# Last stage: 548-column picks, and one head's product on VectorE from PSUM

## The diff under test

`pick` takes one operation of 548 columns per head instead of two. For that the last expert's score is written 36 times by a new TensorE matmul, `last_scores`, into the first 36 columns of bank 4p+3, right behind bank 4p+2 in one PSUM tensor; the dense and expert results move to columns 128 to 255 of that bank (`results`). `add_experts` therefore waits for the picks of the same tile in the current turn. Of the first tile (p = 0) the last head's picks stay in PSUM, over the scores, and VectorE multiplies them with the exponentials itself; GpSimd's product of that tile covers three heads. The diff, cut to its core:

```diff
-        bank = [ctx.enter_context(nc.psum_tensor(f"bank{n}", [P, 512], F32)) for n in range(8)]
+        banks = ctx.enter_context(nc.psum_tensor("banks", [P, 8 * 512], F32))
+        bank = [banks[:, n * 512:(n + 1) * 512] for n in range(8)]
...
+        def scores_of(p):
+            return banks[:, (4 * p + 2) * 512:(4 * p + 2) * 512 + WIDE]
+        def results(p):
+            return bank[4 * p + 3][:, P:P + D]
...
             def weigh(i, p):
                 pool.wait_ge(pp_ready, 2 * i + p + 1)
-                pool.wait_ge(picked_ready, 1 + 2 * i + p + 1)
-                pool.tensor_tensor(pp[p][:, :, :], pp[p][:, :, :], picked[p][:, :, :], ALU.mult).then_inc(weighed, 1)
+                if p == 0:
+                    pool.wait_ge(three_picked, i + 1)
+                else:
+                    pool.wait_ge(picked_ready, 1 + 2 * i + p + 1)
+                heads = slice(0, HP - 1 + p)
+                pool.tensor_tensor(pp[p][:, heads, :], pp[p][:, heads, :], picked[p][:, heads, :], ALU.mult).then_inc(weighed, 1)
...
             def silus(i, p):
                 act.wait_ge(norm_ready, 2 * i + p + 1)
                 act.wait_ge(weighed, 2 * i + p + 1)
+                if p == 0:
+                    act.wait_ge(picked_ready, 1 + 2 * i + 1)
...
             def scores(i, p):
                 pe.wait_ge(picked_ready, 1 + 2 * i - 2 + p + 1 if i is not FIRST else 1)
-                pe.matmul(bank[4 * p + 2][:, :], xt[p][:, :], down_t[:, :], start=True, stop=True).then_inc(score_mm, 1)
+                pe.matmul(bank[4 * p + 2][:, :], xt[p][:, :], down_t[:, :], start=True, stop=True)
+            def last_scores(p, first=False):
+                pe.matmul(bank[4 * p + 3][:, 0:SUMS], xt[p][:, :], down_t[:, PE_N - 1:PE_N].broadcast_to([P, SUMS]),
+                          start=first, stop=True, skip_group_check=True).then_inc(score_mm, 1)
             def down(i, p):
                 pe.wait_ge(h1_ready, 1 + 2 * i + p + 1)
-                pe.wait_ge(x4_ready, 1 + 2 * i - 2 + p + 1 if i is not FIRST else 1)
+                if i is not FIRST:
+                    pe.wait_ge(x4_ready, 1 + 2 * i - 2 + p + 1)
+                else:
+                    pe.wait_ge(picked_ready, 1 + p + 1)
                 for c in range(FC):
-                    pe.matmul(bank[4 * p + 3][:, 0:D], h1[p][:, c, :], w_down_t[:, c, :], start=c == 0, stop=False)
+                    pe.matmul(results(p), h1[p][:, c, :], w_down_t[:, c, :], start=c == 0, stop=False)
...
-            def add_experts(j, p):
+            def add_experts(j, p, more=True):
                 pe.wait_ge(wt_ready[p], 1 + j + 1)
+                if more:
+                    pe.wait_ge(picked_ready, 1 + 2 * j + 2 + p + 1)
                 for c in range(FC):
-                    ins = pe.matmul(bank[4 * p + 3][:, 0:D], w_t[p][:, c, :], up_e[:, c, :], start=False, stop=c == FC - 1)
+                    ins = pe.matmul(results(p), w_t[p][:, c, :], up_e[:, c, :], start=False, stop=c == FC - 1)
                 ins.then_inc(out_mm, 1)
...
                     if more:
                         scores(i + 1, p)
+                        last_scores(p)
                         up(i + 1, p)
...
             def pick(i, p):
-                got = bank[4 * p + 2]
...
-                for lo, hi, scores in ((DENSE, WIDE, got[:, PE_N - 1:PE_N].broadcast_to([P, SUMS])), (0, DENSE, got[:, :])):
-                    for h in range(HP):
-                        ins = dve.scalar_tensor_tensor(out=picked[p][:, h, lo:hi], in0=vv[p][:, h, lo:hi],
-                                                       scalar=best[p][:, h, TOP - 1:TOP], in1=scores,
-                                                       op0=ALU.is_ge, op1=ALU.mult)
+                for h in range(HP):
+                    own = p == 0 and h == HP - 1
+                    ins = dve.scalar_tensor_tensor(out=scores_of(p) if own else picked[p][:, h, :], in0=vv[p][:, h, 0:WIDE],
+                                                   scalar=best[p][:, h, TOP - 1:TOP], in1=scores_of(p),
+                                                   op0=ALU.is_ge, op1=ALU.mult)
+                    if own or p == 0 and h == HP - 2:
+                        ins.then_inc(own_picked if own else three_picked, 1)
+                if p == 0:
+                    dve.wait_ge(own_picked, i + 1)
+                    dve.wait_ge(pp_ready, 2 * i + 1)
+                    ins = dve.tensor_tensor(pp[0][:, HP - 1, :], pp[0][:, HP - 1, :], scores_of(0), ALU.mult)
                 ins.then_inc(picked_ready, 1)
```

More of the change, by code:

```diff
@@ L197, in program @@
         held, cleared = sem("held"), sem("cleared")
+        three_picked, own_picked = sem("three_picked"), sem("own_picked")
         consts, pool_steps, dve_steps, act_steps = sem("consts"), sem("pool_steps"), sem("dve_steps"), sem("act_steps")
@@ L1092, in _ @@
                 scores(FIRST, p)
-            for p in two:
-                up(FIRST, p)
             last_tokens_t(NB - 1)
             pe.wait_ge(xt3_ready, NB)
+            for p in two:
+                last_scores(p, first=True)
+                up(FIRST, p)
             turn(FIRST, None, True)
@@ L1112, in _ @@
             for p in two:
-                add_experts(NT // 2 - 1, p)
+                add_experts(NT // 2 - 1, p, more=False)
         @block.vector
@@ L1450, in result @@
                 xs = x_all[:, bass.ds(2 * j + p, 1), :].rearrange("p o d -> p (o d)")
-                dve.tensor_tensor(xs, xs, bank[4 * p + 3][:, 0:D], ALU.add).then_inc(x4_ready, 1)
+                dve.tensor_tensor(xs, xs, results(p), ALU.add).then_inc(x4_ready, 1)
             def turn(i, j, more):
```

## The program it belongs to

```python
q = einsum('btd,ed->bte', x, W_q)                       # per head, two halves
sim = einsum('pbthn,hkpn->pbthk', q, keys)              # 64 scores per half
scores_xy, idx_xy = top_k(sim, 8)
all_scores = sx[..., :, None] + sy[..., None, :]        # 64 sums per head
scores, pk = top_k(all_scores, 8)
de = down_embed[indices]; ue = up_embed[indices]
w = silu(einsum('btd,bthkd->bthk', x, de) * softmax(scores))
experts_states = einsum('bthk,bthkd->btd', w, ue)
dense = einsum('bti,di->btd', silu(einsum('btd,id->bti', x, W_up)), W_down)
return x + dense + experts_states
```

## The kernel as it stood

| what | value |
|---|---|
| time before, median of 3 runs | 538.76 us (535.54 to 539.25) |
| the profiled execution: its own time, its span | 537.44 us, 535.3 us |
| busy: PE, VectorE (DVE), ScalarE (ACT), GpSimd (POOL) | 411.0, 376.7, 349.0, 345.6 us |
| mean granted TensorE clock | 0.885 of full speed |
| steady turn of the last stage (first picks at 450.01, next at 466.47) | 16.46 us |
| longest lines in the chain of work that ended last | DVE picks L1432 10%, ACT SiLU L728 6%, PE L1055, L1043, L1049 5% each |
| GpSimd's products L485, 31 in all: busy, idle before them | 149.8 us, 23.5 us (20.0 for the picks) |

### One profiled run, no edit

The page is one execution under the profiler, slowest core; times in us unless marked ns, Lnnn a source line. Parts: engine busy times, 40 slices in busy tenths (PEclk is TensorE's granted clock), DMA queues, the critical chain, the costliest instruction groups (busy, mean ns, idle before and its releaser), DMA issues.

```text
span 535.3 us, 9355 instructions
## 1 busy us (share of the span) xinstructions
PE 411.0 (77%) x2528; PEld 338.7 (63%) x2528; DVE 376.7 (70%) x1597; ACT 349.0 (65%) x652; POOL 345.6 (65%) x254
## 2 busy tenths in 40 slices
PE   3858788838999824876877877888888778897775
PEld 2647666717999814765546666677667557776565
DVE  4648776501232214988689999999999999999992
ACT  2452653422222203888598988898988988989985
POOL 5316777660000064561379899888898888988885
PEclk9897996577999965678688999988999998999999
DMA  6981010012786211110000000000000000000000
GB/s 200 335 219 58 21 36 24 21 39 73 212 230 186 78 48 39 39 41 10 6 6 16 15 20 20 10 20 10 20 20 10 20 10 20 20 19 10 18 2 21
DMA packets 42417, 29.70 MB, mean 55 GB/s; under 512 B 4155, under 2 KB 38555, under 8 KB 42395
## 3 DMA queue, kind: packets, MB, share of 16 engines
q1 hardware_dynamic: 38539, 22.85, 15.0%
q0 software_dynamic: 2624, 6.30, 3.6%
q10 hardware_dynamic: 1232, 0.31, 0.3%
HBM read 18.95 MB, written 8.39 MB: 51 GB/s over the span
## 4 chain that ended last, share of the span: by engine, by line
PE 25%; DVE 12%; ACT 8%; issue 6%; POOL 3%; ACTq 0%; DVEq 0%; POOLq 0%
DVE picked_sb L1432 10%; ACT arena_sb L728 6%; PE bank L1055 5%; PE bank L1043 5%; PE bank L1049 5%; PE bank L1064 4%; POOL arena_sb L485 3%; PE bank L1038 3%; PE bank L1071 2%; DVE arena_sb L1445 1%; ACT xh_sb L518 0%; ACT arena_sb L722 0%; PE bank L1109 0%; DVE x_all_sb L1451 0%; ACT h_sb L708 0%
## 5 line engine op out<-in xcount | busy, mean ns | idle before, releaser
L485 POOL TENSOR_TENSOR arena_sb<-arena_sb,picked_sb 128x2192 f32<-128x2192 f32 x31 | 149.8, 4857 | 23.5 <-DVE picked_sb L1432 20.0
L1432 DVE SCALAR_TENSOR_TENSOR picked_sb<-arena_sb,best_sb,bank 128x36 f32<-128x36 f32 (+1 forms) x256 | 107.8, 493 | 1.2
L1064 PE MATMUL bank<-ident_sb,arena_sb 128*128 128x128 f32 x496 | 66.5, 292 | 32.3 <-DVE arena_sb L1445 31.6
L477 POOL TENSOR_TENSOR arena_sb<-near_sb,sim_y_sb 128x1536 f32<-128x1536 f32 x32 | 87.9, 2773 | 0.5 <-DVE near_sb L1396 0.5
L728 ACT ACTIVATE arena_sb<-arena_sb,bsum_sb 128x548 f32<-128x548 f32 x124 | 82.9, 740 | 5.7 <-POOL arena_sb L485 5.6
L1064 PEld LDWEIGHTS bank<-ident_sb,arena_sb 128*128 128x128 f32 x496 | 61.6, 162 | 35.5 <-issue 30.2
L450 POOL DMA_INDIRECT picked_sb<-made,made_row_sb x32 | 30.9, 965 | 79.4 <-DMA made<-arena_sb 70.5
L722 ACT ACTIVATE arena_sb<-arena_sb 128x2192 f32<-128x2192 f32 x32 | 65.3, 2042 | 0.2
L1055 PE MATMUL bank<-w_down_t_sb,h_sb 128*128 128x128 f32 x256 | 34.7, 279 | 14.7 <-DVE x_all_sb L1451 14.0
L1043 PEld LDWEIGHTS bank<-xt_sb,w_up_t_sb 128*128 128x128 f32 x256 | 34.3, 196 | 15.4 <-issue 15.4
L1055 PEld LDWEIGHTS bank<-w_down_t_sb,h_sb 128*128 128x128 f32 x256 | 31.1, 191 | 17.6 <-issue 17.6
(11 more groups left out here) (179 smaller groups left out, 869.0 us busy)
## 6 DMA issues: line engine op xcount, KB each, us to landing
w_sb<-w SPq DMA_DIRECT2D x32, 256.0 KB, 3.3
x_all_sb<-x SPq DMA_DIRECT2D x8, 256.0 KB, 3.2
slots<-arena_sb POOLq DMA_DIRECT2D x4, 512.0 KB, 8.5
arena_sb<-slots SPq DMA_DIRECT2D x16, 128.0 KB, 3.0
made<-arena_sb SPq DMA_DIRECT2D x16, 128.0 KB, 1.9
xt_sb<-x_t_sb SPq DMA_DIRECT2D x32, 64.0 KB
out<-x_all_sb SPq DMA_DIRECT2D x32, 64.0 KB, 1.5
ctx_t_sb<-ctx_t SPq DMA_DIRECT2D x8, 154.0 KB, 3.6
```

The lines of the kernel that those rows point to most:

```text
L477: pool.tensor_tensor(vv[p][:, 0:HP - 1, 0:DENSE].rearrange("p h (i j) -> p h i j", i=XI), near[p][:, 0:HP - 1, TOP:2 * TOP].unsqueeze(3).b ...
L485: pool.tensor_tensor(pp[p][:, :, :], pp[p][:, :, :], picked[p][:, :, :], ALU.mult).then_inc(weighed, 1)
L1064: ins = pe.matmul(bank[4 * p][0:n, c * P:(c + 1) * P], pp[p][:, h, c * P:c * P + n], ident[:, :], is_transpose=True, start=h == 0, stop=h ...
L1432: ins = dve.scalar_tensor_tensor(out=picked[p][:, h, lo:hi], in0=vv[p][:, h, lo:hi], scalar=best[p][:, h, TOP - 1:TOP], in1=scores, op0=AL ...
```

## Timing with the edit

New time over old: 1.0309, so slower.

| | before | after |
|---|---|---|
| time, median of 10 runs each | 537.83 us (535.54 to 540.78) | 555.08 us (551.17 to 561.59) |
| ratio to before, 95% interval | | 1.0309 (1.027 to 1.0347) |
| span of the profiled execution | 535.3 us | 553.0 us |
| steady turn of the last stage | 16.46 us | 17.65 us; 2 of 15 turns 19.1 to 19.2 us |
| busy in a turn: VectorE, GpSimd | 15.3 to 15.5, 15.1 us | 15.1, 14.0 us |

What follows compares the result with a forecast made beforehand. A three-engine ring, not one engine, sets the last stage's turn: -1.0 + 1.05 + 0.8 + 0.4 = +1.25 us, over fifteen turns +19 us, less about 1 us in the drain: 556 us, range 546 to 563.

Steps and rivals of the forecast that it cites:

- the wait of the expert products: Last stage, TensorE: second tile's expert products start after its picks, ahead of the dense products; +0.8 us per turn.
- the extra score products: Last stage, TensorE: two extra 36-column score products with weight loads, 0.2 us each, +0.4 us per turn.
- the ring: Last stage: VectorE's picks, TensorE's dense products, scores and up-projections, then SiLU releasing the next picks, set the 16.46 us turn.
- GpSimd doesn't: Last stage: if GpSimd sets the turn and TensorE has slack, 1.2 us less per turn; faster by over 1%: 0.05.
- The picks: Last stage, VectorE: four 36-column picks per tile removed, 0.5 us saved per tile, 1.0 per turn.
- the product: Last stage, VectorE: product of 548 columns after a semaphore round trip and the first tile's exponentials, +1.05 us per turn.
- A drain about 1 us shorter: After the last turn: the drain gains about 1 us from GpSimd's shorter product.
- the ring's first part: Last stage, VectorE: picks of both tiles, 450.01 to 457.14, released by the SiLU of the second tile.

## Afterwards

### Why the prediction was right

The main cause of the slowdown: a ring of waits over three engines (VectorE's picks, TensorE's dense products, scores and up-projections, ScalarE's SiLU, and the next picks) sets the last stage's turn. The change makes TensorE's part of it 1.14 us longer, by the wait of the expert products for the picks and by the extra score products; what VectorE saves on its picks the new product takes back; and the engine that is relieved, GpSimd, is not on the ring. So the turn grew by 1.19 us. Regular turns of five kernels show it part by part:

| kernel | regular turn | step | time, median |
|---|---|---|---|
| before | 16.46 us | | 537.83 us |
| with only the wait of the expert products for the picks | 17.15 us | +0.69 | 558.27 us |
| with the extra score products too | 17.60 us | +0.45 | 558.57 us |
| with picks of 548 columns too | 17.06 us | -0.54 | 545.8 us |
| with the last head's product on VectorE too (the change) | 17.65 us | +0.59 | 555.08 us |

The three kernels in the middle were timed beside a kernel before of 538.9 us. The times do not follow the turns in every row, because some turns were 1.5 to 1.7 us longer, with TensorE at half speed in part of them: eight in the profile with the wait alone, two with the extra score products and two in the changed kernel, none with the picks of 548 columns.

- That the ring binds, and GpSimd doesn't: right. With all four heads' product back on GpSimd, 1.15 us more a turn, the changed kernel got 9 us faster (545.8 us). GpSimd's idle time before its products had risen from 23.5 to 56.9 us.
- The wait of the expert products, put at +0.8 us a turn: 0.76 by the two traces, 0.69 with the wait alone. The expert and the score results share a PSUM bank now, and the wait keeps TensorE from writing the one while VectorE reads the other. A kernel that leaves out only this wait was not tried, since it would have TensorE write a bank while VectorE reads it. The Trainium skill, PSUM — Partial Sum Buffer, "PSUM bank collisions raise a hardware error", asks for semaphores by bank (and quadrant of partitions), not by address; no run here shows such a collision.
- The extra score products, put at +0.4 us: 0.38 by the traces, 0.45 as a step.
- The picks, put at -1.0 us (0.5 a tile), and the product, put at +1.05: taken one at a time, both were too large by almost the same amount, -0.54 and +0.59. The picks of the second tile saved the 0.5 us. Those of the first saved nothing by themselves, because VectorE needs ScalarE's exponentials next, with the product or without: with picks of 548 columns alone it waited 0.38 us for them, and part of the product then filled that wait. The forecast had counted a wait for the exponentials in the product's 1.05 and none in the picks' 1.0. Together it was right: from the SiLU's end to the second tile's picks -0.5 + 1.05 = +0.55 us was forecast, and 4.55 after against 4.00 before was measured. But the ring had changed there: before, the picks of the first tile filled that time, and after, ScalarE's table load and exponentials did, 3.33 us, and the product behind them.
- A drain about 1 us shorter: wrong. From GpSimd's last product for a first tile to the end of the span it took 15.95 us before and 16.3 after. GpSimd was on that path before, and its last products did end 0.7 us sooner after. But TensorE had become the longer path: its expert products waited for the second tile's picks there too, and with the clock down (0.66 from 540.5 to 545.5 us) eight of them took 2.05 us and the sixteen dense products 2.70 us, where they had taken 2.02.
- Not foreseen: two turns 1.5 us longer, with TensorE at half speed in part of them, 3 us in all. Against it, the stage's first turn was 1.1 us shorter (15.07 us, 16.18 before), with 1.1 us less work for GpSimd in it, and the stage's first product began 1.2 us earlier, which was not traced to the change.

So +19 - 1 = 18 us was forecast and 17.25 us measured. The ring, and +1.25 us a turn against 1.19, were right as reasoned, but for the ring's first part, which passed from VectorE to ScalarE. That the total came so close is partly luck: the two long turns and the drain cost some 4 us that were not forecast, the earlier start and the shorter first turn gave back some 2, and fourteen turns grew where fifteen had been counted.

### What to carry to other kernels

Where three engines are each busy for some 90% of a turn, follow one turn backwards until it closes on itself. An engine that is busy for 92% of the turn, as GpSimd was here (15.1 of 16.46 us), need not be on that ring, and work taken from it becomes idle time. Price a layout change by the waits that it brings: here 36 columns beside another result in a PSUM bank put eight matmuls behind the picks. A saving ahead of a join with another engine counts only up to what that engine delivers.

### What the runs showed of the hardware

- Beside a GpSimd product, a VectorE product of 548 columns took 0.72 us with one operand in PSUM, and 4.11 us with both in SBUF; in the second case it ended 0.58 us after GpSimd's. GpSimd's own time was the same (3.69 and 3.68 us).
- TensorE's granted clock fell from 2.4 to 1.2 GHz within some turns after idle times of 2.1 to 2.3 us, and not in others of the same kernel after the same idle time. A fall cost nothing where the slow stretch lay beside VectorE's picks (16.46 us at a clock of 0.91 in the kernel before, and 17.65 us at 0.89 in the changed one), and 1.5 to 1.7 us a turn where it lay on the expert and dense products or the scores behind the wait.
